# Five images per block in a scan kernel: no barrier between them, one sum for the counts, side work in new places

**Trace summary.** How to read it: one execution, slowest core, us unless ns; L and a number is a source line. 1 busy time by engine, 2 the same in 40 slices (tenths; PEclk the granted TensorE clock), 3 DMA queues, 4 the chain that set the end, 5 groups by cost and what they waited for, 6 DMA issues and landing times. The chain is left out here.

```text
span 8849.6 us, 152951 instructions
## 1 busy us (share of the span) xinstructions
PE 7997.2 (90%) x53760; PEld 6225.3 (70%) x53760; DVE 7757.0 (88%) x10187; ACT 7411.5 (84%) x12928; POOL 7282.2 (82%) x5965
## 2 busy tenths in 40 slices
PE   6899999999999999999999999999999999999987
PEld 4677777777766777777777767777777776777765
DVE  3898889898888988898989989888989888989886
ACT  4888888898888888888988888888889888888875
POOL 2888888888888888888888888888888888888885
PEclk8999999999999999999999999999999999999998
DMA  1222222222222222222222222222222222222221
GB/s 42 68 71 74 71 69 69 69 69 71 71 71 68 66 74 71 71 70 67 69 72 71 70 69 66 73 68 72 71 66 69 73 71 70 70 68 69 71 71 36
DMA packets 321433, 605.44 MB, mean 68 GB/s; under 512 B 40962, under 2 KB 43715, under 8 KB 320579
## 3 DMA queue, kind: packets, MB, share of 16 engines
q1 hardware_dynamic: 320578, 594.31, 21.6%
HBM read 556.42 MB, written 20.97 MB: 65 GB/s over the span
## 5 line engine op out<-in xcount | busy, mean ns | idle before, releaser
L974 POOL TENSOR_TENSOR g<-h,c_all 128x1024 f32<-128x1024 f32 x2048 | 4899.6, 2392 | 1146.8 <-DVE h L1057 696.3
L783 ACT ACTIVATE da<-dt,a_neg 128x512 f32<-128x512 f32 x4096 | 2784.3, 713 | 250.8 <-DVE h L1057 244.7
L469 PE MATMUL ps<-ident,ub 128*128 128x128 f32 x16384 | 2426.2, 279 | 568.4 <-DVE h L1057 540.1
L1057 DVE TENSOR_TENSOR_SCAN h<-da,ps 128x512 f32<-128x512 f32 x2048 | 2412.6, 1207 | 458.7 <-issue 184.6
L469 PEld LDWEIGHTS ps<-ident,ub 128*128 128x128 f32 x16384 | 1889.3, 143 | 1161.2 <-DVE h L1057 573.7
L1057 DVE TENSOR_TENSOR_SCAN h<-da,h,ps 128x512 f32<-128x512 f32 x2048 | 2527.1, 1266 | 190.6 <-PE ps L469 117.6
L795 ACT ACTIVATE ub<-u_tok,b_tok 128x256 f32<-128x256 f32 x5120 | 2248.4, 497 | 456.6 <-PE ps L469 253.4
L473 PE MATMUL ps<-ident,g 128*128 128x128 f32 x16384 | 2286.5, 276 | 6.8 <-POOL g L974 6.6
L473 PEld LDWEIGHTS ps<-ident,g 128*128 128x128 f32 x16384 | 1915.7, 142 | 490.6 <-issue 473.9
L960 POOL TENSOR_SCALAR ub<-u_tok,b_tok 128x256 f32<-128x256 f32 x3072 | 1625.8, 538 | 189.6 <-DVE u_tok L1145 112.6
L772 ACT ACT_TABLE_LOAD x510 | 654.3, 1283 | 9.0
(11 more groups left out here) (124 smaller groups left out, 9363.3 us busy)
## 6 DMA issues: line engine op xcount, KB each, us to landing
c_all<-c_rows SPq DMA_DIRECT2D x2048, 256.0 KB, 3.2
x_in<-in_x SPq DMA_DIRECT2D x32, 512.0 KB, 4.1
t_old<-t SPq DMA_DIRECT2D x32, 512.0 KB, 3.2
out<-tile_b SPq DMA_DIRECT2D x32, 512.0 KB, 4.2
c_rows<-rows SPq DMA_DIRECT2D x128, 32.0 KB, 1.6
w_conv<-in_conv_rows SPq DMA_DIRECT2D x1, 512.0 KB
f_w<-in_f_w SPq DMA_DIRECT2D x2, 256.0 KB
hid<-in_in_proj SPq DMA_DIRECT2D x1, 256.0 KB
```

Source lines behind the costliest of these rows:

```text
L469: return nc.tensor.transpose(o, src, ident[:])
L783: act.activation(da[:, n % 2, half, :], dt[:, slot, half, :], ACT.Exp, scale=a_neg[:, r, half, s:s + 1]).then_inc(da_made, 1)
L974: pool.tensor_tensor(g[:, n % 2, :, :], h[:, n % 2, :, at:at + BANK], c_all[:, n % RING, :].unsqueeze(1).to_broadcast([P, NH, BANK]), ALU.mult
L1057: dve.tensor_tensor_scan(h[:, n % 2, half, at:at + BANK], da[:, n % 2, half, :], ps[:, DB + half, :], before, ALU.mult, ALU.add).then_inc( ...
```

**Old kernel.**

- median of 3 runs: 8853.92 us (8848.43 to 8857.32)
- the profiled execution: 8851.37 us, its span 8849.6 us
- mean granted TensorE clock: 0.973
- busy share of the span: PE, DVE, ACT, POOL: 90%, 88%, 84%, 82%
- turns: four written out, in the loop: 4, 30

**Task.**

```
x = attention(x) + x                              # softmax(Q K^T) V, 1024 x 1024 per image
t = tokens(x)
# Mamba, forward and backward, 256 channels x 16 states:
h = dA_t * h + dBx_t                              # step by step over 1024 tokens
y = einsum(h, C_t)
t = t + m + mlp(layer_norm(m))                    # m = forward + backward
# feed-forward on the heaviest half of the tokens:
weights = layer_norm(t) @ wr + br
sel = top_k(weights, 512)[:511]                   # per image of 1024 tokens
t = t + n + where(selected, ffn(n) * weights, 0)  # n = layer_norm(t)
```

**Change tried.** Three things change.

Five consecutive turns of the loop become one block: the loop runs 6 groups of 5 images (`turns(first, count, ...)`), and each engine's stream is written five times in a row, without barrier, clearing or jump in between. The turns that are written out stay single, with a barrier each. Inside a block semaphores count on: `since(s, v)` adds to each awaited value what the images before have counted (`PER_IMAGE`). Where the barrier has kept two images apart, waits are added (`joined`): for instance, SP waits for the last read of `x_in` before it loads the next, PE for the output's copy before it transposes `x_in`, ACT for the output's landing before it overwrites its source, and scan, `ub` and `g` wait at an image's first steps as they do at others.

The two adds of the counts become one reduction over the three rows, into a tile of its own.

The slots of nearly all side work are new.

```diff
+    JOINED = 5
-    AT_TAPS = ((18, 19, 21), (86, 95, 98), (152, 153, 154), (206, 207, 208))
+    AT_TAPS = ((31, 31, 34), (90, 98, 99), (155, 155, 155), (210, 214, 219))
-    AT_MT = (24, 29)
-    AT_T1OLD = 18
+    AT_MT = (33, 37)
+    AT_T1OLD = 29
-    AT_RANK = (207, 210, 216, 219, 222, 226, 230, 235)
-    AT_WK = 239
+    AT_RANK = (202, 205, 205, 209, 209, 209, 212, 217)
+    AT_WK = 223
-    AT_FFN = (231, 234, 236, 239, 240, 240, 241, 241)
-    AT_T3 = (245, 246)
-    AT_OUT = 244
-    AT_OUTKEEP = 247
-    AT_STORE = 253
+    AT_FFN = (211, 212, 214, 214, 216, 233, 238, 241)
+    AT_T3 = (224, 245)
+    AT_OUT = 245
+    AT_OUTKEEP = 248
+    AT_STORE = 251
...
+                def sp_turn(sp, j):
+                    image, joined = first + j, j > 0
+                    def since(s, v):
+                        return j * PER_IMAGE[s.num] + v
...
+                    if joined:
+                        sp.wait_ge(v_made, since(v_made, 0))
                     if nxt:
                         sp.dma_start(x_in[:], I["x"][image + 1]).then_inc(x_loaded, 16)
...
                         if at == AT_XT:
-                            pe.wait_ge(x_loaded, 16)
+                            pe.wait_ge(x_loaded, since(x_loaded, 16))
+                            if joined:
+                                pe.wait_ge(out_kept, since(out_kept, 0))
...
-                        if n:
-                            dve.wait_ge(dbx_made, NH * (n - 1) + half + 1)
+                        if n or joined:
+                            dve.wait_ge(dbx_made, since(dbx_made, NH * (n - 1) + half + 1))
...
-                            dve.tensor_tensor(heavier[:, 1, :], heavier[:, 0, :], heavier[:, 1, :], ALU.add
-                                              ).then_inc(summed, 1)
-                            dve.wait_ge(summed, 1)
-                            dve.tensor_tensor(heavier[:, 2, :], heavier[:, 1, :], heavier[:, 2, :], ALU.add
-                                              ).then_inc(summed, 1)
-                            dve.wait_ge(summed, 2)
-                            dve.scalar_tensor_tensor(w_kept[:], heavier[:, 2, :], float(KEPT), w_col[:], ALU.is_lt, ALU.mult
+                            dve.tensor_reduce(rank[:], heavier[:].rearrange("p a b -> p b a"), AX.X, ALU.add
+                                              ).then_inc(summed, 1)
+                            dve.wait_ge(summed, since(summed, 1))
+                            dve.scalar_tensor_tensor(w_kept[:], rank[:], float(KEPT), w_col[:], ALU.is_lt, ALU.mult
                                                      ).then_inc(w_kept_made, 1)
...
-        with nc.Fori(1, B - 1) as image:
-            turn(image, last=True, now=True, nxt=True)
+        with nc.Fori(0, (B - 2) // JOINED) as group:
+            turns(group * JOINED + 1, JOINED, last=True, now=True, nxt=True)
```

More of the change, by code:

```diff
@@ L382, in split, with turns @@
             return k % QUARTERS // NCH, k % NCH, k % 2, s
-        def turn(image, last, now, nxt):
+        def turns(first, count, last, now, nxt):
             prepared = [k for k in range(QUARTERS) if (now if k < QUARTERS - 1 else nxt)]
@@ L423, in load_c @@
                         if s == 0 and n:
-                            sp.wait_ge(c_stored, prep(k - 1, 16, 16))
-                        if now and (n >= RING or last and n == RING - 1):
-                            sp.wait_ge(g_made, n - RING + 1 + left)
+                            sp.wait_ge(c_stored, since(c_stored, prep(k - 1, 16, 16)))
+                        if now and (n >= RING or last and n == RING - 1 or joined):
+                            sp.wait_ge(g_made, since(g_made, n - RING + 1 + left))
                         sp.dma_start(c_all[:, n % RING, :], c_rows[k % QUARTERS, s:s + 1, :].to_broadcast([P, BANK])
@@ L763, in _, with act_turn, since @@
                                 turn_ub(ALL, half)
-                @block.scalar
-                def _(act):
+                @block.tensor
+                def _(pe):
+                    for j in range(count):
+                        pe_turn(pe, j)
+                def act_turn(act, j):
+                    image, joined = first + j, j > 0
+                    def since(s, v):
+                        return j * PER_IMAGE[s.num] + v
                     held = [""]
@@ L947, in _, with pool_turn, since @@
                                     decay(ALL + n, half)
-                @block.gpsimd
-                def _(pool):
+                @block.scalar
+                def _(act):
+                    for j in range(count):
+                        act_turn(act, j)
+                def pool_turn(pool, j):
+                    image, joined = first + j, j > 0
+                    def since(s, v):
+                        return j * PER_IMAGE[s.num] + v
                     def scale_u(n):
@@ L1039, in _, with dve_turn, since @@
                                 scale_u(ALL + n)
-                @block.vector
-                def _(dve):
+                @block.gpsimd
+                def _(pool):
+                    for j in range(count):
+                        pool_turn(pool, j)
+                def dve_turn(dve, j):
+                    image, joined = first + j, j > 0
+                    def since(s, v):
+                        return j * PER_IMAGE[s.num] + v
                     def scan(n, half):
```

504 lines of the change are left out of this document (271 added, 233 removed).

**Effect.** New time over old: 0.9753, so faster.

The changed kernel takes 8630.11 us (median of 4 runs, 8618.24 to 8655.97) against 8855.62 us (8848.43 to 8859.26) before, measured beside it: a ratio of 0.9753, 95% interval 0.9741 to 0.9764. The profiled execution took 8629.83 us, its span 8628.1; the mean granted clock is 0.978 instead of 0.973. The prediction said 8610 us, in a range of 8480 to 8765.

A forecast was written before the change was run, and what follows sets the result against it. No engine bounds the whole image; time is lost at the seam between images. Seams 184, counts 19, moved side work 31 and t1 copy 10 make 244 us off 8851.4: about 8610 us, range 8480 to 8765.

The forecast's parts named there:

- the seams: Between two images inside a block: 24 seams without a barrier, each worth 7.65 us, together 184 us.
- counts: On DVE, reduction at 0.16 and selection at 2.2 replace 2.95 us: 0.6 us an image, 19 us.
- ties and pile: Ranks moved on DVE: ties save 3.3 us, fuller seventh stretch loses 2.6; taken as 1 an image, 31 us.
- the bounds of 170 and 204: Range for 24 seams, comparing three steps around one with the slowest and fastest change of quarter.
- the prediction's other end of 81: Selection on DVE unhindered at 0.17 us instead of held beside POOL's g: 2.6 us an image, 81 us.
- a floor of 29.10: Shortest eight-step stretch with little DVE work, taken in us as the least the last stretch could shrink to from 37.3.
- The other moves: Attention steps moved by a step or two inside PE-bound stretches, their work the same: costed at nothing.
- the prediction's own test: Stated sign of being wrong: stretches of an image costed at nothing change by more than 1 us.
- The t1 copy: SP's t_old DMA stops delaying loads of c; of POOL's 1.36 us stall, 0.3 an image counted, 10 us.
- One (x_in late): Seams only half won: x_in lands late behind the output's DMA and PE waits; 8700 to 8833 us, chance 0.22.
- Two: Slower, 8871 us: work piled into the seventh stretch isn't given back, the last stays at 37.3; chance 0.10.
- Three: Ties and pile both turn out well and the selection meets an idle POOL: 8420 to 8540 us, chance 0.15.

The follow-up runs named there:

- the last run: Changed kernel with first comparison at slot 201, 15 images in a block, and ScalarE's second four normalizing instructions at slot 179 instead of 175: 8533.25 us.

**Why the prediction was right, and which of its steps were not.**

The sum was 244 us against 8851.4; the change gave 225. The largest term, the seams, was right in kind; that the total came so close is in part luck. The joining gave 43 us less than its 184. The last two stretches of an image gave 4.8 us an image, joined against after in the table, where counts, ties and pile had 1.6: some 100 more over 31 images. The stretches that were costed at nothing, or at the copy's 0.3, took back 1.8 an image, some 56.

*The seams, 184 us.* Sound in kind. Three steps went from 17.63 to 10.36, 7.3 us instead of 7.65: 24 of them are 174, between the bounds of 170 and 204. As an edit by itself the joining gave 141. The step that failed is that the rest of the image would stay as it was. The waits on higher counts show no cost of their own, but in the joining alone `u` meets g in 14 images instead of 2, and 0.9 + 0.2 + 0.4 = 1.5 us of an image went back in steps 45 to 47. That it does so because the image starts at another distance from POOL's g is a reading, not shown.

*The counts, 19 us.* The run of the two adds gave 16, not clear of noise, and that they agree is luck. The reduction was priced at 0.16 and took 0.155, beside a running instruction of POOL in 31 of 32 images. The selection was to be caught beside g at 2.2; it took 0.94, as in its new place it meets another, shorter instruction of POOL, the gating product (1.28 us). In the old place it took 2.38. DVE's saving was thus larger than predicted, and in steps 55 to 57 it is worth 2.1 us an image, 66 us, nearer to the prediction's other end of 81. The 16 are what was left of it in a run in which fewer first ties met g. The rule of the Trainium skill (SBUF — State Buffer, section "Who interferes with whom"), that a two-input VectorE instruction and a GpSimd one that reads SBUF exclude each other while a reduction doesn't take part, agrees with all of these rows: 2.38 beside g, 0.94 beside the shorter product, 0.155 for the reduction.

*Ties and pile, net 1 us an image or 31.* This term was mis-sized. Seven ties escaped (0.36 us in the mean), one met g in 23 of 32 images, and the ties' mean is 0.557 against a predicted 4.2 / 8 = 0.52. But the pile did not lose 2.6 us, it won. The last stretch was held to a floor of 29.10, the shortest stretch with little DVE work; it fell to 27.30, below that floor, since it had lost other engines' work as well. Against the joining alone the last stretch became 9.4 us shorter and the seventh 4.6 longer, and 2.5 of the 4.6 go when the first tie moves by one slot. Undoing the whole tail cost 186 us, six times the 31.

*The other moves, at nothing.* This failed by the prediction's own test: stretches that were costed at nothing changed by over 1 us. Against the joining alone, the second, fourth and fifth grew by 2.4, 3.1 and 4.7 and the first and sixth shrank by 2.8 and 5.3. That "their work is the same" did not make their places free: the table is one order, and its parts pay only together. The front's rows by themselves are worth 205 us here, the tail's 186, and yet all the slots together gained 84 with the reduction.

*The t1 copy, 10 us.* POOL's 42.3 us of waiting for the ring are gone, as predicted; what that brought is not visible, as other work moved in the second stretch too, which became 2.4 us longer.

*The rivals.* One (x_in late) did not happen: output and image overlap, and PE came 1.1 us after the landing by the median. Two's condition, a last stretch that stays at 37.3, was far off. Three's time, 8420 to 8540, is reached only once the first comparison is moved, which no step of the prediction saw: it had priced that tie at 1.36 us of DVE, and the cost lay behind it, in PE's stall and the clock.

**What to carry to other kernels.**

A table of hand-set slots is costed as a whole: find the place where the moved work lands on every engine, since work "moved by a step or two" sets how the rest fits. When barriers go, look again at instructions of two engines that only missed each other by luck: put a two-input VectorE instruction where POOL's long one cannot start beside it, as one slot did here for 97 us. When two runs differ by little, compare the same steps of like images: the two adds cost 2.1 us where they stand and 0.5 in the mean of the whole. A floor is read from the work that is left in a stretch, not from another stretch that happens to be short.

**What the runs showed of the hardware.**

- A short VectorE instruction with two SBUF inputs beside POOL's g costs more than its own delay: a tie of 2.54 us instead of 0.35 kept PE idle for 3.45 us, and the clock was 0.66 over the step that followed. Moving it by one slot gave 97 us, 4.2 for each of the 23 images in which it took over 2.5.
- By the records the tie began 0.03 us before g (4016.55 and 4016.58) and yet was the one that waited, so starts that close do not tell who comes first.
- The same stall of PE, 2.68 us in step 45, is followed by a half clock in one image (0.66 in step 46) and not in another (1.00); so is one of 2.0 us in step 51 of the last run (0.77 and 1.00). What decides it is open; so an image's time is no single number, though nothing in its instructions differs.
- A barrier at a block's end costs more when it is rare than the earlier trace rows says: 19.18 us over three steps instead of 17.63, with DVE idle for 7.33 us in place of 6.11. The five ends between blocks take 18.9 in the mean; with the same slots and a barrier behind every image it is 17.6, so the new slots are not the cause. What is was not tried.
